# A channel gate moved from row arithmetic on VectorE to column sums and broadcast matmuls on TensorE

### What does this kernel compute?

```
y = x.mean(axis=(2, 3))                                   # one number per channel
offset = conv1d(y, w_offset, padding 1)                   # 3 offsets per channel, 3 taps each
pos = arange(c) + arange(3) - 1 + offset
v = linear interpolation of y at pos (0 outside)          # 3 values per channel
out = einsum('k,bkc->bc', w_deform, v) + b_deform
attn = sigmoid(out)
return attn * x
```

### What was edited?

The channel sums become a column: each residual tile T is the weight matrix and the column rrs of reciprocal deviations is multiplied by it, and a matmul of ones with rsh gives the shift's part; the mean's factor goes into the weights at the start. The offsets come from a matmul with the broadcast column ycol as weights and woff_sh as moving rows, and the weighted sums from three more with wycol and the tent. The sigmoid is then taken over a whole row of 128 channels on every partition, and the matmul that spread it ("rows") leaves the list.

```diff
-    ("gate", "sigmoid", 1), ("attend", "shift", 3), ("gate", "rows", 1), ("nibble", "hidden2", 2),
+    ("gate", "sigmoid", 1), ("attend", "shift", 3), ("nibble", "hidden2", 2),
...
-        yrow_ps = misc[:, 64:192]
-        arow_ps = misc[:, 192:320]
+        off_ps = misc[:, 0:3 * P]
+        ysum_ps = misc[:, 3 * P:3 * P + 1 + TI]
+        zrow_ps = misc[:, 3 * P:4 * P]
...
# ScalarE, gate
                 elif step == "tent":
-                    act.wait_ge(s["npos_ready"], b + 1)
-                    for k in range(3):
-                        last = act.activation(tent[:, k, :], iota_c[:], ACT.Abs, bias=npos[:, k:k + 1])
-                    last.then_inc(s["distance"], 1)
+                    act.wait_ge(s["off_done"], b + 1)
+                    act.activation(tent[:], off_ps.rearrange("p (k c) -> p k c", k=3), ACT.Abs, bias=negc[:]
+                                   ).then_inc(s["distance"], 1)
                     act.wait_ge(s["distance"], b + 1)
                     act.activation(tent[:], tent[:], ACT.Relu, scale=-1.0, bias=1.0).then_inc(s["tent_ready"], 1)
                 elif step == "exp":
+                    used(act, "t3_added", b)
                     act.wait_ge(s["z_ready"], b + 1)
-                    act.activation(att[:, 1:2], att[:, 0:1], ACT.Exp, scale=-1.0).then_inc(s["ez_done"], 1)
+                    act.activation(arow[:], zrow_ps, ACT.Exp, scale=-1.0, bias=nbdef[:]).then_inc(s["ez_done"], 1)
...
# TensorE, gate
                 if step == "mean":
-                    pe.wait_ge(s["y3_ready"], b + 1)
-                    used(pe, "yrow_saved", b)
+                    used(pe, "ez_done", b)
+                    pe.wait_ge(s["shift_r"], b + 1)
+                    pe.matmul(ysum_ps[:, 1:1 + TI], ones_f[:], rsh[:], start=True, stop=True)
                     for j in range(TI):
-                        last = pe.matmul(yrow_ps, mean_w[:], y[:, j, :], start=(j == 0), stop=(j == TI - 1))
+                        last = pe.matmul(ysum_ps[:, 0:1], T[:, b * TI + j, :], rrs[:, j:j + 1],
+                                         start=(j == 0), stop=(j == TI - 1))
                     last.then_inc(s["ysum_done"], 1)
-                elif step == "rows":
-                    pe.wait_ge(s["att_ready"], b + 1)
-                    pe.matmul(arow_ps, att[:, 3:4].to_broadcast([P, P]), ident[:], start=True, stop=True
-                              ).then_inc(s["arow_done"], 1)
+                elif step == "offsets":
+                    pe.wait_ge(s["ycol_ready"], b + 1)
+                    pe.matmul(off_ps, ones_b[0:1, :], place[:].rearrange("p k c -> p (k c)"), start=True, stop=False)
+                    pe.matmul(off_ps, ycol[:].to_broadcast([P, P]), woff_sh[:].rearrange("p k c -> p (k c)"),
+                              start=False, stop=True).then_inc(s["off_done"], 1)
+                elif step == "value":
+                    pe.wait_ge(s["tent_ready"], b + 1)
+                    pe.wait_ge(s["wycol_ready"], b + 1)
+                    for k in range(3):
+                        last = pe.matmul(zrow_ps, wycol[:, k:k + 1].to_broadcast([P, P]), tent[:, k, :],
+                                         start=(k == 0), stop=(k == 2))
+                    last.then_inc(s["z_ready"], 1)
...
# VectorE, gate
                     dve.wait_ge(s["ysum_done"], b + 1)
-                    dve.tensor_copy(yrow[:], yrow_ps).then_inc(s["yrow_saved"], 1)
-                    dve.wait_ge(s["yrow_saved"], b + 1)
-                    link(dve.tensor_tensor(hat[:], woff_sh[:], bc(yrow[:].unsqueeze(1), [P, 3, P]), ALU.mult))
-                    link(dve.tensor_reduce(off[:], hat[:], X, ALU.add))
-                    dve.tensor_tensor(npos[:], nbase_c[:], off[:], ALU.subtract).then_inc(s["npos_ready"], 1)
-                elif step == "value":
-                    dve.wait_ge(s["tent_ready"], b + 1)
-                    link(dve.tensor_tensor(hat[:], tent[:], bc(yrow[:].unsqueeze(1), [P, 3, P]), ALU.mult))
-                    link(dve.tensor_reduce(val3[:], hat[:], X, ALU.add))
-                    link(dve.tensor_tensor(val3[:], val3[:], wdef[:], ALU.mult))
-                    link(dve.tensor_reduce(att[:, 0:1], val3[:], X, ALU.add))
-                    dve.tensor_tensor(att[:, 0:1], att[:, 0:1], bdef[:], ALU.add).then_inc(s["z_ready"], 1)
+                    dve.tensor_reduce(ycol[:], ysum_ps, X, ALU.add).then_inc(s["ycol_ready"], 1)
+                    dve.wait_ge(s["ycol_ready"], b + 1)
+                    dve.tensor_scalar(wycol[:], wdef[:], ycol[:], None, ALU.mult).then_inc(s["wycol_ready"], 1)
                 elif step == "sigmoid":
                     dve.wait_ge(s["ez_done"], b + 1)
-                    link(dve.tensor_scalar(att[:, 2:3], att[:, 1:2], 1.0, None, ALU.add))
-                    dve.reciprocal(att[:, 3:4], att[:, 2:3]).then_inc(s["att_ready"], 1)
+                    link(dve.tensor_scalar(arow[:], arow[:], 1.0, None, ALU.add))
+                    link(dve.reciprocal(arow[:], arow[:]))
                 elif step == "add":
-                    dve.wait_ge(s["arow_done"], b + 1)
-                    link(dve.tensor_tensor(y[:], y[:], bc(arow_ps.unsqueeze(1), [P, TI, P]), ALU.mult))
+                    dve.wait_ge(s["y3_ready"], b + 1)
+                    link(dve.tensor_tensor(y[:], y[:], bc(arow[:].unsqueeze(1), [P, TI, P]), ALU.mult))
                     dve.tensor_tensor(rows_of(b), rows_of(b), y[:], ALU.add).then_inc(s["t3_added"], 1)
```

More of the change, by code:

```diff
@@ L139, in bass_metaformer @@
         ones_b = sb("ones_b", [P, P], BF16)
-        mean_w = sb("mean_w", [P, P])
+        ones_f = sb("ones_f", [P, P])
         mhalf = sb("mhalf", [P, TI])
@@ L143, in bass_metaformer @@
         iota16 = sb("iota16", [P, TI, 16])
-        iota_c = sb("iota_c", [P, P])
-        nbase_c = sb("nbase_c", [P, 3])
+        negc = sb("negc", [P, 1])
+        place = sb("place", [1, 3, P], BF16)
         ramp8 = sb("ramp8", [P, TI, E])
@@ L169, in bass_metaformer @@
         bdef = sb("bdef", [P, 1])
+        nbdef = sb("nbdef", [P, 1])
         gateT = sb("gateT", [P, E])
@@ L237, in bass_metaformer @@
         carry = sb("carry", [P, TI])
[L238 to L241, removed]
+        ycol = sb("ycol", [P, 1])
+        wycol = sb("wycol", [P, 3])
         tent = sb("tent", [P, 3, P])
-        val3 = sb("val3", [P, 3])
-        att = sb("att", [P, 4])
+        arow = sb("arow", [P, P])
         xr = [sb(f"xr{i}", [P, TI, ROW]) for i in range(2)]
@@ L300, in bass_metaformer @@
               "shift_r var_d rstd_d shift_d yn_ready t2_added t3_added feat_ready feat_turned featT_saved "
-              "layer_done relu_done res_done y3_ready ysum_done yrow_saved npos_ready distance tent_ready "
-              "z_ready ez_done att_ready arow_done xf_ready xf_turned xfT_saved logits_done gap_ready egap_done "
+              "layer_done relu_done res_done y3_ready ysum_done ycol_ready wycol_ready off_done distance tent_ready "
+              "z_ready ez_done xf_ready xf_turned xfT_saved logits_done gap_ready egap_done "
               "cnt_ready pos_done slots_ready scattered0 scattered1 g_loaded0 g_loaded1 we_loaded0 we_loaded1 g_turned "
@@ L469, in _ @@
                 pool.affine_select(out=shift[:, j, :], in_=shift[:, j, :], compare_op=ALU.not_equal, fill=1.0,
-                                   base=j - 1, pattern=[[-1, P]], channel_multiplier=1)
+                                   base=1 - j, pattern=[[-1, P]], channel_multiplier=1)
             exact = dict(allow_small_or_imprecise_dtypes=True)
@@ L478, in _ @@
             pool.memset(ones_b[:], 1.0)
-            pool.memset(mean_w[:], 1.0 / PIX)
+            pool.memset(ones_f[:], 1.0)
             pool.memset(cum[:], 0.0)
@@ L483, in _ @@
             pool.iota(iota16[:], pattern=[[0, TI], [1, 16]], base=0, channel_multiplier=0, **exact)
-            pool.iota(iota_c[:], pattern=[[1, P]], base=0, channel_multiplier=0, **exact)
-            pool.iota(nbase_c[:], pattern=[[-1, 3]], base=1, channel_multiplier=-1, **exact)
+            pool.iota(negc[:], pattern=[[1, 1]], base=0, channel_multiplier=-1, **exact)
+            pool.iota(place[:], pattern=[[1, 3], [1, P]], base=-1, channel_multiplier=0, **exact)
             pool.iota(ramp8[:], pattern=[[0, TI], [-1, E]], base=E, channel_multiplier=0, **exact)
@@ L925, in constants @@
                 dve.wait_ge(s["pool_consts"], 1)
+                dve.tensor_scalar(nbdef[:], bdef[:], -1.0, None, ALU.mult)
+                link(dve.tensor_scalar(wdef[:], wdef[:], 1.0 / PIX, None, ALU.mult))
+                link(dve.tensor_scalar(woff[:], woff[:], 1.0 / PIX, None, ALU.mult))
                 for k in range(3):
```

### What did one profiled run look like?

One profiled execution on the slowest core, in us unless ns is written; L12 is line 12 of the kernel. 1 busy time (PEld: TensorE's weight loads), 2 busy tenths in 40 slices (PEclk: granted clock), 3 DMA queues, 4 the chain that ended last, 5 costly groups with the idle time before them and its releaser, 6 DMA issues.

```text
span 627.3 us, 8826 instructions
## 1 busy us (share of the span) xinstructions
PE 442.9 (71%) x2612; PEld 340.2 (54%) x2612; DVE 331.9 (53%) x1350; ACT 302.2 (48%) x754; POOL 284.6 (45%) x308
## 2 busy tenths in 40 slices
PE   3637769798696885967956831206999999999063
PEld 3424656657565574555742721203878777878053
DVE  3344658978687787796867353301332323332174
ACT  4435586965867777668643332102333434343033
POOL 6010121358377474683745737370444466445400
PEclk9867768887687877977765555556999999999655
DMA  3079700112011031110000000003133332120397
GB/s 90 3 265 405 313 1 1 34 36 70 6 39 60 26 96 51 35 36 12 24 10 7 6 2 11 3 1 112 43 111 112 110 119 76 72 64 39 136 398 298
DMA packets 23587, 52.29 MB, mean 83 GB/s; under 512 B 6482, under 2 KB 11684, under 8 KB 23545
## 3 DMA queue, kind: packets, MB, share of 16 engines
q1 hardware_dynamic: 15736, 36.91, 16.7%
q0 software_dynamic: 6656, 10.69, 4.9%
q10 hardware_dynamic: 1152, 4.19, 1.6%
HBM read 23.11 MB, written 31.88 MB: 88 GB/s over the span
## 4 chain that ended last, share of the span: by engine, by line
PE 37%; ACT 17%; DVE 12%; POOL 12%; issue 9%; DMA 6%; SPq 5%; POOLq 0%; ACTq 0%; DVEq 0%
POOL slots L446 7%; PE fb L847 6%; PE misc L858 5%; PE md L847 5%; PE gx L858 5%; SPq L370 4%; PE fb L720 4%; ACT y L545 3%; ACT yn L545 3%; ACT xn L545 3%; DMA out<-xfT 3%; PE md L771 3%; PE md L776 2%; ACT h L602 2%; POOL rrs L437 2%
## 5 line engine op out<-in xcount | busy, mean ns | idle before, releaser
L446 POOL DMA_INDIRECT slots<-xr,slot x128 | 136.9, 1069 | 111.6 <-DVE slot L1112 63.7
L517 POOL DMA_INDIRECT pair<-yo,dest x80 | 78.7, 984 | 85.7 <-DVE yo L1151 64.7
L651 ACT ACTIVATE he<-fb,b1c 128x512 f32<-128x512 f32 (+1 forms) x48 | 29.2, 616 | 111.8 <-PE fb L847 111.8
L787 PE MATMUL misc<-y,mean_w 128*128 128x128 f32 x128 | 29.3, 422 | 32.3 <-ACT y L545 32.3
L699 PE MATMUL fa<-ident,xn 128*128 128x128 f32 x96 | 20.3, 359 | 41.5 <-ACT xn L545 19.8
L602 ACT ACTIVATE h<-md 82x512 f32<-82x512 f32 x64 | 36.1, 589 | 26.7 <-PE md L771 26.6
L787 PEld LDWEIGHTS misc<-y,mean_w 128*128 128x128 f32 x128 | 27.4, 326 | 33.2 <-ACT y L545 33.2
L776 PEld LDWEIGHTS md<-w3n,h 82*128 82x128 f32 x256 | 36.0, 227 | 13.2 <-ACT h L602 13.2
L776 PE MATMUL md<-w3n,h 82*128 82x2 f32 x256 | 36.7, 278 | 5.5 <-ACT h L602 5.5
L858 PEld LDWEIGHTS gx<-w,he 128*128 128x128 f32 x320 | 37.6, 192 | 4.0 <-issue 3.6
L858 PEld LDWEIGHTS misc<-w,he 128*128 128x128 f32 x320 | 37.5, 192 | 3.6 <-issue 3.1
(11 more groups left out here) (217 smaller groups left out, 997.2 us busy)
## 6 DMA issues: line engine op xcount, KB each, us to landing
pair<-zero SPq DMA_DIRECT2D x16, 512.0 KB, 9.9
slots<-empty SPq DMA_DIRECT2D x8, 660.0 KB, 8.0
g<-slots SPq DMA_DIRECT2D x8, 660.0 KB, 5.3
xin<-in_x SPq DMA_DIRECT2D x8, 512.0 KB, 3.6
w<-in_w SPq DMA_DIRECT2D x16, 256.0 KB, 3.1
slots<-xr,slot POOLq DMA_INDIRECT x128, 2.3
out<-xin ACTq DMA_DIRECT2D x4, 512.0 KB, 4.8
out<-xfT ACTq DMA_DIRECT2D x4, 512.0 KB, 5.0
```

Source lines behind the costliest of these rows:

```text
L446: pool.indirect_dma_start(out=slots_d.ap(), out_offset=bass.IndirectOffsetOnAxis(ap=slot[b % 2][:, k, j:j + 1], axis=0), in_=xr[b % 2][:, ...
L517: pool.indirect_dma_start(out=pair_d.ap(), out_offset=bass.IndirectOffsetOnAxis(ap=dest[par][:, t:t + 1], axis=0), in_=yo[par][:, t, :], i ...
L651: act.activation(he[q % 2][:, f, 0:n], first_ps[f][:, 0:n], ACT.Gelu, bias=b1c[:, bass.ds((2 * i + par) * FC + f, 1)]).then_inc(s["gelu_do ...
L787: last = pe.matmul(yrow_ps, mean_w[:], y[:, j, :], start=(j == 0), stop=(j == TI - 1))
```

### What were the times without the change?

| | before |
|---|---|
| time, median of 3 runs (lowest, highest) | 625.28 us (623.8, 627.42) |
| profiled execution, its own time | 629.11 us |
| span of its profile | 627.3 us |
| TensorE busy | 442.9 us, 71% |
| VectorE busy | 331.9 us, 53% |
| ScalarE busy | 302.2 us, 48% |
| GpSimd busy | 284.6 us, 45% |
| mean granted TensorE clock | 0.772 |
| channel sums, 128 matmuls on TensorE | 29.3 us |

### Faster or slower?

The kernel now needs 2.1% more time.

| | before | after |
|---|---|---|
| time, median | 626.35 us (4 runs, 623.8 to 628.24) | 638.15 us (4 runs, 637.21 to 641.2) |
| ratio, 95% interval | 1 | 1.0213 (1.0169 to 1.0256) |
| profiled execution, its own time | 629.11 us | 637.75 us |
| span of its profile | 627.3 us | 635.9 us |
| TensorE busy | 442.9 us | 466.8 us |

The kernel became slower by 2.1%. VectorE lost 13.6 us of busy time and TensorE gained 23.9 us. Not all of TensorE's gain is new work: the same 256 last products of the nibble network took 46.0 us where they had taken 36.7. The profiled execution of before was a long one for that kernel, so the two traces lie 8.6 us apart where the medians lie 11.8 us apart.

The account below looks back on a forecast made before the run. A closed ring of steps, 41.0 us per image, was taken as the bound; 1.0 + 0.7 + 0.6, about 2.3 us, for some seven images gives 16 us, less 1 to 2 us at the end: 639 us, range 629 to 650.

Parts of the forecast that it names:

- the weighted sums: On TensorE ahead of the scores: six added passes over 128 columns at 0.12 us, 0.7 us.
- the ring: Closed chain from gated-row multiply through normalisation, GpSimd power, scatters, row scalings, products and scores; added time paid once per image.
- The distance on the ring: Growth of the ring by the new work ahead of the maximum: 1.0 + 0.7 + 0.6, about 2.3 us.
- the two float32 passes of the offsets: On TensorE ahead of the scores: two passes over 384 columns, about 1.0 us together with a short bf16 one.
- the bf16 one: Short bf16 pass of the offsets on TensorE, counted within the offsets' about 1.0 us.
- the reciprocal of a row: On VectorE ahead of the maximum: 128 columns take about 0.9 us, ending some 0.7 us behind the scores.
- 0.6 us: Last term of the ring's sum, after 1.0 and 0.7, with the whole-row reciprocal ending behind the scores.
- paid in full for each image: In the image phase: the ring's about 2.3 us recurs for some seven images, 16 us.
- The gain of the serial tail: Last image gets back 1 to 2 us, its sums no longer waiting 3.19 us for the scaling.
- The strongest other way: TensorE's idle gaps take the products, early sums shorten serial ends up to 3.2 us twice: 619 us; faster (over 0.5%) 0.06.

### Why was the prediction right on the time, and where its sum was off?

The forecast was 639 us, slower; 638.15 us was measured. The main cause of the measured outcome is that TensorE's new products for the gate stand in its order ahead of the attention scores of another image, on a ring of steps that every image has to pass. From the gate's power on GpSimd to the multiply of the gated rows an image of the steady part (the third to the sixth) took 24.58 us where it had taken 22.30, and these four images put the changed kernel 6.1 us further behind. With the weighted sums alone computed twice this way grew by another 0.85 us and the kernel took 644.65 us. With the offsets' products alone moved into an idle gap of TensorE it shrank by 1.26 us and the same work took 628.34 us, 0.25% above the kernel before (interval 0 to 0.5%), though a part of that gain came from a higher clock in the first and the last images. The fall of the clock is not the main cause: in the steady part the stretch of the ring in which the clock differed, the last transposes of xn, the normalised rows that attention reads, and the query products behind them, took 4.1 us after and 4.2 us before. With sums that stream 128 columns the profiled mean clock was 0.777, above the 0.772 of before, and the time was 640.22 us. At the start of the pipeline the clock did cost something, as said below.

**The distance on the ring, forecast 2.3 us, was 2.28 us.** This is the way from the gate's power to the multiply, as means of four images. The parts were near their estimates: the two float32 passes of the offsets 0.91 us and the bf16 one 0.33 us, partly overlapping; the weighted sums 0.68 us; the reciprocal of a row 0.95 us against 0.9. With the sigmoid put back to one column the distance fell by 0.88 us, where 0.6 us stood in the sum for its part.

**That this is paid in full for each image was the step that failed.** The period, the time from one image's multiply to the next, grew by 1.53 us, from 40.99 to 42.52, and not by 2.3: the way back from the multiply to the next power became 0.75 us shorter. The scatters on it, GpSimd's indirect transfers, took 1020 ns each where they took 1072, which for eight is 0.4 us; the rest was not traced to a cause. For seven images 16 us were forecast; at the multiply of the seventh the changed kernel was 12.5 us behind (339.75 against 352.27 us), and 5.2 of these were there by the second image already.

**The start of the pipeline hid a second cost.** By the multiply of the second gated image the trace was already 5.2 us behind (136.25 against 141.46 us), more than twice 2.3. On the chain of waits the second hidden layer of the nibble network began 0.93 us later beside the first gated image, behind the new products. Another 1.75 us came from the last products of the nibble network, which took 5.71 us at a granted clock of 0.63 where they had taken 3.96 at 0.92:

```profile
102.22 3.96 PE L776 MATMUL md<-w3n,h 82*128 82x2 f32 x32 [0.68 <-ACT h L602]
```

```profile
103.31 5.71 PE L775 MATMUL md<-w3n,h 82*128 82x2 f32 x32 [0.68 <-ACT h L601]
```

The first line is of the kernel before, the second of the changed one. This was not forecast.

**The gain of the serial tail, forecast 1 to 2 us, was larger.** The last image's way from power to multiply fell from 17.69 to 15.06 us, 2.6 us, since its sums no longer wait for 3.19 us of row scaling. With the sums held back alone it took 18.33 us and the kernel 641.67 us. In all, the lead of the kernel before shrank at the end from 11.4 to 8.0 us between the last steady image's multiply and the last normalisation.

So the forecast time came out by luck, by errors that cancel: less per steady image and more given back at the end, against more at the start. In the traces 5.2 + 6.1 - 3.3 = 8.0 us at the last normalisation; what follows adds 0.6 us, and the medians lie 3 us further apart than the two profiled executions.

**The strongest other way**, in which TensorE takes the products in idle gaps and early sums shorten the serial ends, for 619 us, did not happen: the products stood on the ring, and the end of the last image gave back 2.6 us. But such a gap exists. With the offsets' products moved ahead of the transposes of xn, TensorE still waited 1.42 us for ScalarE before these.

### What carries over to other kernels?

In a pipeline where engines keep one order of steps, relieving one engine helps only if its work lies on the ring that sets the period; first find the ring in the chain of waits, and then ask of each new operation between which two members of the ring it stands. The same products lengthened the ring in one place of the order, and in another, where the engine waits anyway, they gave back 1.26 us of it for each image; the 9.8 us by which the whole kernel fell hold a gain by the clock too. A sigmoid over a broadcast row saves the matmul that spreads a column, but pays the reciprocal for 128 columns, 0.95 us here, ahead of everything behind it on VectorE.

### What did the hardware show that was not expected?

Sums of the same duration left TensorE at different clocks. The kernel before streams 128 columns in each pass of its sums, the changed one streams a single column; either keeps the engine busy for about 3.6 us. Stretches of the kernel before, the sums and the transposes of xn behind them (busy us of PE, PEld, DVE, ACT, POOL with counts, then granted clock, DMA share, GB/s):

```profile
242.20:246.00 3.80, 3.78 (x29) 3.77 (x30) 0.72 (x3) 3.80 (x11) 0.39 (x2) 0.56 0.00 0
246.40:249.20 2.80, 1.38 (x9) 1.02 (x10) 2.56 (x16) 2.50 (x7) 0.00 (x0) 0.95 0.00 0
```

The same stretches of the kernel with the sums in the changed form, but held back to start as late:

```profile
250.00:254.10 4.10, 4.03 (x25) 4.06 (x26) 2.60 (x15) 4.10 (x12) 0.31 (x2) 0.50 0.02 4
254.60:257.20 2.60, 2.08 (x9) 1.69 (x10) 2.38 (x16) 2.06 (x6) 0.00 (x0) 0.50 0.00 0
```

Behind wide sums the granted clock was 0.95, behind narrow ones 0.50, with TensorE busy throughout the sums in both; the two levels are 2.4 and 1.2 GHz. The Trainium skill, page "TensorE: Matmul & The Clock Gate", section "What's actually happening", lists these two states and says that the default state is throttled and that activity releases it; the trace agrees on the two levels, and it shows here that the engine's busy time in the profile does not tell which one follows. With the wide form put into the early place as the only edit, the granted clock right behind the sums was 0.89 (250.1 to 252.0 us), where the changed kernel had 0.50 (251.5 to 254.1 us); but TensorE then waited 3 us, and the transposes ran at 0.50 again.

In the steady part the ring hardly felt it: the transposes lost 0.4 us for an image, but the query products behind them took 2.56 to 3.41 us where they had taken 3.40 to 3.58. The images whose query products took 2.6 us passed from the gate's power to the multiply in 24.2 us, those with 3.3 and 3.4 us in 24.9 and 25.1 us.
